# A fused patch-attention and self-attention block: copied query tiles for the unit matmuls, and a new order of the lead-in

## The diff under test

The queries of chunks 1 to 11 are copied by ScalarE into a new double buffer in which each query tile lies contiguously (`pack_queries`), and the units take their weights from there; chunk 0 still reads the strided queries. In the lead-in eight value tiles and five units of chunk 1 stood ahead of the first scores; now six value tiles and two units do, and the rest comes between the first scores. The three pieces of the normalised input are all computed ahead of their low parts. In the first block's pipeline, step NT + 1 also takes the weighted sums (`patch_sums`) ahead of the transposes. The list of semaphores, which gains `q_packed`, is left out.

```diff
--- before.py
+++ after.py
@@ -74,7 +74,7 @@
 UNITS_AT, UNITS_AHEAD = [1, 4, 1, 4, 1, 4], 5
 PARTS_AT = 4
 
-COPY_AT, TOQ_AT, BACK_AT = 9, 3, 4
+COPY_AT, PACK_AT, TOQ_AT, BACK_AT = 9, 10, 3, 4
 K0, Q0, K1, Q1 = ([(b, w, c) for c in range(NCH)] for b in range(B) for w in range(2))
 PROJ = [*K0[:2], Q0[0], *K0[2:], *Q0[1:4], *K1[:2], Q0[4], K1[2], Q0[5], *K1[3:], *Q1]
 LOW_ON_DVE, IN_LEAD = 4, 10
@@ -215,6 +215,8 @@
         res = put("res", [B * C, 2, CH], F32, o); o += 8 * CH
         assert o <= o_r
 
+        qu = put("qu", [3 * C, 2, IT, P], F32R, o_r)
+
         ps = ctx.enter_context(nc.psum_tensor("ps", [P, 8, 512], F32))
 
         def wt(name, p0=0, p1=P):
...
@@ -655,7 +657,7 @@
                     last.then_inc(S["scores"], 1)
                 if step in second:
                     second[step]()
-                if step <= NT:
+                if step <= NT + 1:
                     fold_tile(step)
                     patch_sums(step - PV_LAG)
                     transposes(step - TR_LAG)
@@ -730,11 +732,13 @@
                     projected(UNIT_NEEDS[u])
                 if n and i == 0:
                     projected(CHUNK_NEEDS[n])
+                    pe.wait_ge(S["q_packed"], n)
                 if k == THIRD_BANK_FROM:
                     projected(IN_LEAD - 1)
                 if last_unit_in_bank(k) >= 0:
                     pe.wait_ge(S["a_max"], last_unit_in_bank(k) + 1)
-                mm(ps[:, unit_bank(k), 0:MAXU[u][1]], qst[b][0:96, CH * c + t:CH * (c + 1) + t - 2:IT], kst[b][0:96, MAXU[u][0]:MAXU[u][0] + MAXU[u][1]],
+                queries = qu[:, n % 2, t] if n else qst[b][0:96, CH * c + t:CH * (c + 1) + t - 2:IT]
+                mm(ps[:, unit_bank(k), 0:MAXU[u][1]], queries, kst[b][0:96, MAXU[u][0]:MAXU[u][0] + MAXU[u][1]],
                    start=True, stop=True).then_inc(S["a_mm"], 1)
 
             def sums_to_queries(n):
@@ -814,10 +818,9 @@
                 max_scores(0, i)
                 values(2 * i - 20)
                 values(2 * i - 19)
-            for i in range(UNITS_AHEAD):
-                if i < 4:
-                    values(10 + 2 * i)
-                    values(11 + 2 * i)
+            for i in range(2):
+                for j in range(3):
+                    values(10 + 3 * i + j)
                 max_scores(1, i)
 
             for n in range(NCH * B + 1):
@@ -829,6 +832,12 @@
                     if n < NCH * B:
                         for f in range(GROUP):
                             scores(n, GROUP * s + f)
+                    if n == 0 and s == 0:
+                        for i in range(2, UNITS_AHEAD):
+                            max_scores(1, i)
+                    if n == 0 and s == 1:
+                        values(16)
+                        values(17)
                     if s == 0 and 1 <= n <= 9:
                         subtract_high(second_slot(n - 1))
                     if s == 2 and n < 5:
@@ -1032,6 +1041,15 @@
                 A((qst if which else kst)[b][r, CH * c:CH * c + CH], ps[r, proj_bank(m), 0:CH], ACT.Identity,
                   bias=wt("bq" if which else "bk", r.start, r.stop)).then_inc(S["rest_done"], 1)
 
+            def pack_queries(n):
+
+                b, c = divmod(n, NCH)
+                if n >= 3:
+                    act.wait_ge(S["a_mm"], UNITS * (n - 1))
+                act.wait_ge(S["rest_done"], PROJ.index((b, 1, c)) - LOW_ON_DVE + 1)
+                nc.scalar.copy(qu[:, n % 2], qst[b][0:96, CH * c:CH * (c + 1)].rearrange("r (i t) -> r t i", t=IT))\
+                    .then_inc(S["q_packed"], 1)
+
             for m in range(6):
                 project(m)
             for m in range(4, 8):
@@ -1039,8 +1057,9 @@
                 project(m + 2)
             low_part(8)
             low_part(9)
-            for i in range(3):
-                values(i)
+            pack_queries(1)
+            values(0)
+            values(1)
 
             act.wait_ge(S["row_sum"], NT)
             for n in range(NCH * B + 1):
@@ -1050,6 +1069,8 @@
                     if k >= EX:
                         act.wait_ge(S["o_mm"], (k - EX) // (2 * GROUP) + 1)
                     A(ex[:, k % EX], ps[:, 4 + k % 3, 0:CH], ACT.Exp).then_inc(S["s_exp"], 1)
+                    if n == 0 and j == 2 * GROUP - 1:
+                        values(2)
                     if n < 5 and j == 2 * GROUP - 1:
                         project(first_slot(n))
                     if n < 5 and j == 3 * GROUP - 1:
@@ -1060,6 +1081,8 @@
                         low_part(second_slot(n - 1))
                     if j == COPY_AT and n:
                         sums_copy(n - 1)
+                    if j == PACK_AT and n + 2 < NCH * B:
+                        pack_queries(n + 2)
             sums_copy(NCH * B - 1)
 
 
@@ -1293,12 +1316,10 @@
                 V.tensor_tensor(gst1[B * C:P, r], g1[:, r], gst1[0:B * C, r].bitcast(F32), ALU.subtract)\
                     .then_inc(S["g1_low"], 1)
 
-            g_piece(0)
-            g_piece(1)
-            g_piece_low(0)
-            g_piece(2)
-            g_piece_low(1)
-            g_piece_low(2)
+            for f in range(3):
+                g_piece(f)
+            for f in range(3):
+                g_piece_low(f)
 
             def low_part(m):
```

More of the change, by code:

```diff
@@ L257, in build @@
             "tr_mm", "tr_copied", "col_part", "col_sum", "pv_mm", "pv_copied", "fin_mm", "x1_ready",
-            "gn1_ready", "rstd1_ready", "g1_ready", "g1_high", "g1_low", "xbv_ready", "proj_mm", "proj_hi", "proj_rest", "proj_done", "rest_done",
+            "gn1_ready", "rstd1_ready", "g1_ready", "g1_high", "g1_low", "xbv_ready", "proj_mm", "proj_hi", "proj_rest", "proj_done", "rest_done", "q_packed",
             "v_mm", "v_copied", "a_mm", "a_max", "m_parts", "m_row", "s_mm", "s_exp", "ex_sum", "ex_sum_dve", "o_mm", "o_copied",
```

## The computation

```python
x = x + _L0_conv_ref(_gn(x), ...)   # contextual patch attention: scores of 2304 positions against 576 patches,
                                    # softmax, transposed convolution of raw patches, strided convolution
x = x + _L1_conv_ref(_gn(x), ...)

def _L1_conv_ref(x, Wq, bq, Wk, bk, Wv, bv):     # n = 48 * 48 = 2304, c = 32
    q = conv1x1(x, Wq, bq).reshape(b, c, n)
    k = conv1x1(x, Wk, bk).reshape(b, c, n)
    v = conv1x1(x, Wv, bv).reshape(b, c, n)
    scores = einsum('bci,bcj->bij', q, k)
    attn = softmax(scores, axis=-1)
    return einsum('bcj,bij->bci', v, attn)
```

## Where the time went without the edit

| | |
|---|---|
| time, median of 3 runs | 407.34 us (406.85 to 409.54) |
| the profiled execution's own time | 407.47 us |
| its span in the trace | 405.7 us |
| mean granted clock of TensorE | 0.975 |
| TensorE (PE) busy | 366.8 us, 90% |
| weight loads (PEld) busy | 279.2 us, 69% |
| VectorE (DVE) busy | 300.2 us, 74% |
| ScalarE (ACT) busy | 262.7 us, 65% |
| GpSimd (POOL) busy | 250.5 us, 62% |
| the chain that ended last, share of TensorE | 60% |
| TensorE busy from 275 to 300 us | 24.58 of 25.00 us |
| granted clock from 225 to 235 us | 0.65 |

### Its profile

The page is one execution under the profiler, slowest core; times in us unless marked ns, Lnnn a source line. Parts: engine busy times, 40 slices in busy tenths (PEclk is TensorE's granted clock), DMA queues, the critical chain, the costliest instruction groups (busy, mean ns, idle before and its releaser), DMA issues.

```text
span 405.7 us, 7142 instructions
## 1 busy us (share of the span) xinstructions
PE 366.8 (90%) x2414; PEld 279.2 (69%) x2414; DVE 300.2 (74%) x542; ACT 262.7 (65%) x603; POOL 250.5 (62%) x245
## 2 busy tenths in 40 slices
PE   3799997789899999879879999999999999999895
PEld 3687976789897888867447956666566666666542
DVE  4659358988888888879888677677678677768622
ACT  2564657689887788957265466766765665555561
POOL 4153374766667466662320388778778878888951
PEclk9699999999999999989999599999999999999999
DMA  5002510361010000000000000000000000000000
GB/s 145 0 2 31 87 51 0 86 83 43 11 35 19 25 27 25 29 0 2 2 0 0 0 3 2 7 7 0 6 6 7 0 8 6 2 6 7 7 1 10
DMA packets 6899, 7.97 MB, mean 20 GB/s; under 512 B 4240, under 2 KB 4880, under 8 KB 6704
## 3 DMA queue, kind: packets, MB, share of 16 engines
q1 hardware_dynamic: 6720, 7.39, 9.0%
q10 hardware_dynamic: 144, 0.14, 0.1%
HBM read 1.47 MB, written 0.59 MB: 5 GB/s over the span
## 4 chain that ended last, share of the span: by engine, by line
PE 60%; DVE 15%; ACT 9%; POOL 7%; issue 5%; DMA 2%; SPq 0%; DVEq 0%; ACTq 0%; POOLq 0%
PE ps L737 13%; PE ps L787 12%; PE ps L770 8%; PE ps L624 5%; PE ps L653 4%; PE ps L606 4%; POOL rsum L446 4%; POOL prob L421 3%; ACT yt L981 3%; DVE yb L1211 2%; PE ps L747 2%; DVE small L1250 2%; PE ps L756 2%; PE ps L589 2%; PE ps L705 2%
## 5 line engine op out<-in xcount | busy, mean ns | idle before, releaser
L1316 DVE TENSOR_REDUCE small<-ps 128x1 f32<-128x512 f32 (+1 forms) x180 | 107.3, 633 | 39.2 <-PE ps L737 36.7
L1052 ACT ACTIVATE ex<-ps 128x384 f32<-128x384 f32 x216 | 91.1, 492 | 58.2 <-PE ps L770 58.2
L466 POOL TENSOR_TENSOR es<-ex 128x384 f32<-128x384 f32 x69 | 69.5, 1007 | 42.7 <-PE ps L789 23.5
L469 POOL TENSOR_TENSOR es<-es,ex 128x384 f32<-128x384 f32 x69 | 69.5, 1007 | 5.4
L446 POOL TENSOR_TENSOR rsum<-rsum,prob 128x576 f32<-128x576 f32 x36 | 50.7, 1407 | 35.6 <-DVE rsum L1240 35.6
L737 PE MATMUL ps<-kst,qst 96*128 96x512 f32 (+1 forms) x180 | 70.0, 449 | 2.0 <-DVE qst L1309 1.2
L737 PEld LDWEIGHTS ps<-kst,qst 96*128 96x128 f32 x180 | 43.7, 256 | 25.2 <-DVE small L1316 21.2
L770 PE MATMUL ps<-qst,kst 98*128 98x384 f32 x216 | 54.9, 358 | 1.8 <-DMA qst<-small 1.6
L787 PE MATMUL ps<-ex,vst 128*32 128x384 f32 x432 | 53.7, 492 | 0.8 <-issue 0.8
L789 PE MATMUL ps<-es,wts 128*32 128x384 f32 x144 | 53.2, 492 | 0.0
L606 PE MATMUL ps<-yb,gt 120*128 120x120 f32 (+2 forms) x360 | 48.7, 283 | 3.7 <-ACT gt L907 1.4
(11 more groups left out here) (145 smaller groups left out, 585.2 us busy)
## 6 DMA issues: line engine op xcount, KB each, us to landing
prob<-prob SPq DMA_DIRECT2D x12, 252.0 KB, 2.8
mrest<-mst SPq DMA_DIRECT2D x6, 144.0 KB, 5.7
mst<-mst SPq DMA_DIRECT2D x4, 192.0 KB, 4.6
x<-in_x SPq DMA_DIRECT2D x2, 288.0 KB, 4.2
out<-res SPq DMA_DIRECT2D x12, 48.0 KB, 1.5
wts<-in_w SPq DMA_DIRECT2D x1, 512.0 KB, 5.4
wh<-wl SPq DMA_DIRECT2D x4, 108.0 KB, 3.3
qst<-small SPq DMA_DIRECT2D x24, 1.5 KB, 2.0
```

Source lines behind the costliest of these rows:

```text
L466: own(nc.gpsimd.tensor_tensor(v, ex[:, k % EX], ex[:, (k + 1) % EX], ALU.add))
L469: nc.gpsimd.tensor_tensor(v, v, ex[:, (k + 2) % EX], ALU.add).then_inc(S["ex_sum"], 1)
L1052: A(ex[:, k % EX], ps[:, 4 + k % 3, 0:CH], ACT.Exp).then_inc(S["s_exp"], 1)
L1316: V.reduce_max(mx[:, n % 2, t, u:u + 1], ps[:, unit_bank(k), 0:MAXU[u][1]], AX.X).then_inc(S["a_max"], 1)
```

## Timing with the edit

The kernel now needs 0.70% more time.

The changed kernel takes 410.39 us (median of 9 runs, 409.64 to 411.29) against 407.10 us of before in the same runs: a ratio of 1.0070, 95% interval 1.0049 to 1.0092. It became slower by 0.7%, 3.3 us of medians. The prediction had 405.4 us and a range up to 409.0.

What follows compares the result with a forecast made beforehand. TensorE was taken to set the pace in the attention stage, so only time on its own chain counts. Sum: 407.3 - 3.3 (loads) + 2 (copy) - 0.6 (pieces) = 405.4 us, range 401.5 to 409.0.

Steps and rivals of the forecast that it cites:

- Faster weight loads of the units: Attention chunks: contiguous query loads save 60 ns each, exposed at a step's first and last units; 3.3 us in 11 chunks.
- The copy on ScalarE: Between exponentials 10 and 11: about 0.44 us a chunk, stalling TensorE about 0.2 us a chunk, 2 us in ten chunks.
- strongest way to the slower side: Attention chunks: the copy stalls TensorE its full 0.44 us in ten chunks while loads stay hidden, ending at 411.2 us.
- The input pieces: Lead-in: the first low piece no longer waits behind one piece's 0.68 us scaling; the chain starts about 0.6 us earlier.
- The drain's new order: Drain of the first block: the new order is worth nothing readable.
- The order of values, units and first scores: Lead-in: scores start about 2 us earlier, but units and value tiles only move behind them; given nothing.
- the low clock: Lead-in: the low clock, 0.65 granted on the mean from 225 to 235 us, probably stays.

## Afterwards

### Why the prediction was wrong

**The main cause is the copy, by its place in ScalarE's order.** ScalarE copies the queries between exponentials 10 and 11 of a chunk. TensorE's next group of three scores needs the PSUM bank that exponential 11 frees, and TensorE is the engine that sets the pace. In the trace of the changed kernel the time from this group's first score to the unit behind it is 1.12 us where it was 0.62 us. With the copy moved two exponentials earlier, where ScalarE waits for scores anyway, it is 0.62 us again; eight chunks take 114.92 us instead of 118.98, 0.51 us less for each, and the kernel's time falls by 3.8 us, to 0.9976 of the kernel before (0.9952 to 1.0000). With the copy taken out the changed kernel takes 407.96 us, 2.4 us less by ratios and no slower than the kernel before (1.0012, 0.9992 to 1.0033).

**Faster weight loads of the units (forecast 3.3 us in 11 chunks): right in mechanism, a little too large.** The load fell from 256 to 200 ns. With the copy at the earlier place eight chunks take 2.0 us less than before, 0.26 us each against the 0.3 us of the forecast. The gain lies where the forecast put it, at the first and the last units of a step: from the first unit's start to the next score's 0.34 us instead of 0.41, and from the three units behind these scores to what follows 0.64 instead of 0.70 us, in the step at 303 us. Had each of the 165 units that read the copy gained its 56 ns, it would have been 9 us. In whole times the early copy shows less than its chunks: 1.5 us with the new order of the lead-in (1.0012 to 0.9976) and 0.7 us with the old one (0.9955 to 0.9937). The Trainium skill (SBUF — State Buffer, section "Door 1: The DMA port swizzle") says that accesses which cross to a new 16-byte line pay a penalty; the trace agrees, with 256 ns for the weight load at a stride of 12 bytes and 200 ns contiguous.

**The copy on ScalarE (forecast 0.44 us long, a stall of 0.2 us): this step failed, by the copy's size.** The copy took 0.72 us, and exponential 11 started 1.15 us behind exponential 10 instead of 0.38, so it was put off by 0.77 us. The room in front of the waiting score was read about rightly. The forecast had this score about 0.3 us behind the end of exponential 11; it started 0.40 us behind it before (309.60 against 309.20 us) and 0.05 us behind it in the changed kernel (310.69 against 310.64). Of the delay 0.27 us was absorbed and 0.50 us reached TensorE; the forecast let about as much of its 0.44 us be absorbed, and 0.2 was left. Two exponentials that read PSUM contiguously were the wrong row for a copy that reads SBUF at a stride of three elements; whether the source, the stride or the change of type makes the copy longer was not separated. In ten chunks the term is 5 us instead of 2, worked out from 0.5 us a chunk, so loads and copy together lose 2.4 us (the run without the copy) where the prediction had them win 1.3. Its strongest way to the slower side, 411.2 us (its own terms give 411.1), is near the measured 410.39 us by luck in part: it had the loads hidden, which they were not, and nothing for the drain or the order of the lead-in.

**The input pieces (forecast 0.6 us): the size came, the path was another.** From the first scaling to the first unit the chain went from 7.10 to 6.45 us. The forecast said that the first low piece no longer stands behind one piece's scaling. In the code it now stands behind three scalings instead of two, and in the trace it starts 1.89 us after the first scaling instead of 1.64. What went from the chain is the third piece: before, its scaling waited for the first low piece, and its high part on ScalarE (207.04 us, 0.84 us) stood ahead of the first projections' results (207.90 us). Now the three high parts are done on ScalarE 0.57 us before the first projection's result comes. That the sum was right here is luck.

**The drain's new order (forecast nothing): missed.** With the weighted sums ahead of the transposes the first block ends 2.33 us sooner in the trace. Of that, 0.59 us was there before the drain (171.79 against 172.38 us, the last sums ahead of it). Before, TensorE idled 1.48 us ahead of the transposes at 177.22 us, with sums waiting behind them; now these sums come first. In the trace of before the clock then also fell to 0.50, from about 177.5 to 181 us, which none of the seven traces with the new drain shows; what each is worth was not separated. Drain and pieces alone, without the copy and with the old order of the lead-in, made the kernel faster by 1.8 us, to 0.9955 of before (0.9933 to 0.9977). The drain was not run apart from the pieces, so its share of the 1.8 us is read from the trace alone.

**The order of values, units and first scores (forecast nothing): missed, and it costs.** Between otherwise equal kernels the new order was slower by 0.0023, 0.0039 and 0.0057 of the time of before, 0.9 to 2.3 us: with the copy as changed, with the copy early, and without the copy. Only in the last pair do the two intervals lie apart. The prediction moved the same work behind the scores and priced it at zero, and said that the low clock would probably stay. In the traces it grew: the mean granted clock from 205 to 241 us is 0.86 in all four with the old order and 0.72 to 0.81 in the four with the new order. The changed kernel ran at 0.50 (1.2 GHz) from about 210 to 214 and 221 to 234 us, before it was 222 to 232 us. Ahead of the first fall in the changed kernel TensorE was busy for 0.66 and 0.18 us of the two microseconds from 206 to 208 us. This first stretch does not belong to the order, as the kernel with drain and pieces alone has it too, from 210 to 214 us; its second stretch then lasts from 221 to 227 us only. In the second stretch the changed kernel's TensorE waited 0.78 us for the first maxima's transfer and 0.35 us for VectorE. The Trainium skill (TensorE: Matmul & The Clock Gate, Part 1) holds that the slow state is the default and that activity releases it; the trace agrees for the first fall, but the kernel before fell to 0.50 at about 222 us though TensorE was busy for 9.97 of the 10 us from 215 to 225 us.

A rival is that the units of the second chunk, which the new order puts back to back on two PSUM banks, wait for VectorE. With a third bank open sooner that wait of 0.36 us vanished, and the kernel took 1.0024 of before against 1.0012 without it, so it is not the main part; that trace also had more time at the low clock, which leaves a small part open. That the clock makes the loss of the order was not tested. It goes with the order in the eight traces, one for each kernel, and in the whole executions of the seven kernels with the new drain, where the median clock is 0.975 to 0.978 with the old order and 0.966 to 0.971 with the new one, though single executions overlap.

**The account.** By ratios to the kernel before, drain and pieces give -1.8 us, the new order of the lead-in +2.3 us on top of them, and the copy +2.4 us on top of both: +2.9 us, the 1.0070 of the changed kernel. These steps must add up, and the shares depend on their order: with the copy put in first it is -1.8, +3.7 for the copy and +0.9 for the order. With the copy early and the old order put back the kernel takes 404.03 us, 0.9937 (0.9922 to 0.9952). The changed kernel's trace also shows a short low clock at its end, from 388 to 391 us, which the profiled run of before has not. From the ninth to the eleventh of the weighted sums' last steps it takes 27.46 us against 25.99 before; the kernel with the same copy and the old order, whose trace has no such stretch there, takes 26.15. Other traces have such a stretch too, with either order, so about 1.3 us of the 3.8 us between the two traces may belong to this execution and not to the change; the times over nine runs are 3.3 us apart.

### What to carry to other kernels

Work added to an engine with idle time is free only at the places where that idle time lies: look which buffer the next instruction of that engine frees, and for whom. Put it where the engine's own wait for the pacing engine is longer than the added work; here two exponentials earlier made 3.8 us of difference. Size an added operation by a row with its own source and stride, not by one that merely has as many elements, and by how far it puts off the start of the next instruction: here 0.77 us for a copy of 0.72 us.

### What was not expected of the hardware

The copy of 96x384 fp32 elements in SBUF, read at a stride of 12 bytes, took ScalarE 0.72 us (median of 11), where an exponential of the same width from PSUM took 0.49 us. The strided weight load cost 64 ns more than the contiguous one (medians 252 and 188 ns), but behind another matmul none of that showed: three scores followed by a unit took 0.53 us from the first score's start to the unit's with either load (303.05 to 303.58 us before, 303.82 to 304.35 after). The time at 1.2 GHz in the lead-in was about 10.2 us in each of the four traces with the old order of the same TensorE work, and 13.6, 17.0, 20.5 and 20.5 us in the four with the new one. And in the kernel before this clock fell and stayed low from about 222 to 232 us although TensorE was busy for all of the 10 us from 225 to 235 us and for 9.97 of the 10 before.
